# Two adjacency matrices laid out node by node, the five source chunks of a slice innermost, in a graph-network kernel

**Profile.** How to read it: one execution, slowest core, us unless ns; L and a number is a source line. 1 busy time by engine, 2 the same in 40 slices (tenths; PEclk the granted TensorE clock), 3 DMA queues, 4 the chain that set the end, 5 groups by cost and what they waited for, 6 DMA issues and landing times.

```text
span 1553.1 us, 26572 instructions
## 1 busy us (share of the span) xinstructions
PE 1225.3 (79%) x7894; PEld 893.3 (58%) x7895; DVE 796.6 (51%) x2019; ACT 780.4 (50%) x1594; POOL 778.4 (50%) x842
## 2 busy tenths in 40 slices
PE   6577777777676777777777774798859999999995
PEld 3366666666665666666566663555425555545455
DVE  3786857777686867777686785222401100000115
ACT  4487968788786877878787884000000000000011
POOL 3377777777777777777777777774000000000000
PEclk9798989999999999999898997699879999999998
DMA  9339869787797979777786889799998989797960
GB/s 280 152 56 130 116 98 132 117 118 109 110 137 108 136 112 133 106 115 109 110 130 101 123 128 138 252 395 361 365 420 326 366 308 394 280 405 281 403 228 21
DMA packets 235669, 307.19 MB, mean 198 GB/s; under 512 B 189213, under 2 KB 192561, under 8 KB 235553
## 3 DMA queue, kind: packets, MB, share of 16 engines
q1 hardware_dynamic: 206473, 278.38, 69.6%
q0 software_dynamic: 26176, 26.63, 10.0%
q10 hardware_dynamic: 2904, 0.94, 0.4%
HBM read 211.95 MB, written 93.91 MB: 197 GB/s over the span
## 4 chain that ended last, share of the span: by engine, by line
PE 38%; POOL 25%; DMA 12%; issue 12%; DVE 5%; ACT 3%; SPq 3%; ACTq 1%; DVEq 1%; POOLq 0%
POOL body L647 25%; PE ps L1591 21%; DMA body<-rel_rows,body 6%; PE ps L1515 5%; PE ps L1424 4%; DMA body<-weights_t 3%; PE ps L1434 3%; ACT body L742 2%; DVE body L1020 2%; SPq L528 2%; PE ps L1322 1%; DMA counts_t_last<-body 1%; DMA counts_t<-body 1%; PE ps L1543 1%; SPq L563 1%
## 5 line engine op out<-in xcount | busy, mean ns | idle before, releaser
L647 POOL DMA_INDIRECT body<-rel_rows,body x806 | 766.2, 951 | 245.9 <-issue 238.0
L1424 PE MATMUL ps<-body 128*128 128x175 f32 (+5 forms) x2418 | 489.7, 357 | 166.4 <-ACT body L742 154.9
L1424 PEld LDWEIGHTS ps<-body 128*128 128x128 f32 (+1 forms) x2418 | 378.8, 172 | 244.4 <-issue 193.1
L742 ACT ACTIVATE body<-body 128x175 f32<-128x175 bf16 (+3 forms) x808 | 327.5, 477 | 109.8 <-DVE body L1020 84.6
L1591 PE MATMUL ps<-body 128*64 128x375 f32 (+1 forms) x2250 | 355.4, 462 | 27.9 <-DMA body<-weights_t 27.9
L1591 PEld LDWEIGHTS ps<-body 128*64 128x64 f32 x2250 | 187.6, 136 | 187.3 <-issue 116.2
L1434 PE MATMUL ps<-body 128*128 128x65 f32 x1612 | 221.8, 284 | 63.5 <-DMA body<-rel_rows,body 55.5
L1434 PEld LDWEIGHTS ps<-body 128*128 128x128 f32 x1612 | 210.5, 203 | 88.7 <-issue 66.9
L1020 DVE TENSOR_SCALAR body<-body 128x175 bf16<-128x175 f32 (+3 forms) x808 | 245.1, 364 | 0.6 <-issue 0.6
L735 ACT COPY body<-ps 128x950 f32 x203 | 197.4, 973 | 74.3 <-DVE body L998 73.1
L773 ACT COPY y_t<-ps 128x375 f32<-128x375 f32 (+1 forms) x45 | 20.2, 449 | 317.3 <-PE ps L1591 317.3
(11 more groups left out here) (191 smaller groups left out, 434.0 us busy)
## 6 DMA issues: line engine op xcount, KB each, us to landing
body<-weights_t SPq DMA_DIRECT2D x140, 937.5 KB, 7.8
weights_t<-body SPq DMA_DIRECT2D x120, 312.5 KB
counts_t<-body SPq DMA_DIRECT2D x120, 312.5 KB
body<-counts_t SPq DMA_DIRECT2D x40, 937.5 KB, 9.1
body<-rel_rows,body POOLq DMA_INDIRECT x806, 2.5
rel_rows<-body SPq DMA_DIRECT2D x12, 1024.0 KB, 5.9
body<-weights_t_last SPq DMA_DIRECT2D x25, 312.5 KB, 3.0
weights_t_last<-body SPq DMA_DIRECT2D x5, 312.5 KB
```

Of the source, the lines that this page charges most:

```text
L647: pool.indirect_dma_start(out=gathered[:, b % 2, G * k + s, 0:F], out_offset=None, in_=y_dram[:, :], in_offset=bass.IndirectOffsetOnAxis(a ...
L742: last = act.activation(key_w[:, b, KO[s]:KO[s] + KW[s]], key_b[:, b, KO[s]:KO[s] + KW[s]], ACT.Copy, scale=e_stage[:, half, s0 + s, 2:3])
L1424: last = pe.matmul(ps[:, 2 * b + m, CH * SUB[s][0]:CH * SUB[s][1]], sel[:, b, s, :], key[:, b, KO[s]:KO[s] + KW[s]], start=(s == 0), stop= ...
```

**Timings so far.**

- time, median of 3: 1557.99 us
- profiled execution, its own time / span in the trace: 1554.94 / 1553.1 us
- PE, DVE, ACT, POOL busy: 79%, 51%, 50%, 50% of the span
- line 1515 (first product), PE: 450 instructions, 84.5 us, mean 488 ns
- 0 to 960 us: DMA share of the stretch 500 to 800 us: 0.82, at 120 GB/s
- 1100 to 1300 us: PE busy, DMA share: 173.26 of 200 us, 0.92 at 364 GB/s
- granted TensorE clock, mean: 0.922 of full

**Computes.**

```python
# layer 0: msg[e] = h[src[e]] @ weight[type[e]];  out = segment_sum(msg, dst)
# layer 1: agg = segment_sum(x[src], dst) / max(deg, 1);  out = concat(agg, x) @ W.T + b
# layer 2: out = segment_sum(x[src] * edge_weight, dst)
# layer 3: spmm(x) = segment_sum(x[src] * edge_weight, dst)
#          x1 = spmm(x) ... x4 = spmm(x3); scattering differences |x1-x2|, |x2-x4|, ...
#          out = feats @ fc_w.T + bias, then PReLU
x = layernorm(x + layer0(x)); x = layernorm(x + layer1(x))
x = layernorm(x + layer2(x)); x = layernorm(x + layer3(x))
```

**Modification.** The chunk dimension of a slice (five chunks, `CI`) moves from outside the node dimension to inside it: in `stage`, in the two matrices in DRAM, and in the buffers that the products read. The DMA that stores a block now takes 625 values in one piece per partition and slice, where it took five pieces of 125. The moving operand of a product's matmul, which was three runs of 125 values side by side, is now 375 values with a step of five (20 bytes). The buffers, the number of DMAs, matmuls and copies, and their order stay. The copies out of PSUM read five values in a row instead of one. (The branch at line 1137, for edges that don't fit the frames, now adds the two matrices in two instructions.)

```diff
--- before.py
+++ after.py
@@ -172,7 +172,7 @@
         rel_sb = sb("rel_sb", [P, RELS, F])
 
 
-        stage = body.take([P, 2, CH, SD])
+        stage = body.take([P, 2, CG, SD, CI])
         stage_end = body.at
         body.restart()
         src_i, dst_i, typ_i, tmp_i, tmp2_i = [body.take([P, TG, P], I32) for _ in range(5)]
@@ -519,13 +519,13 @@
             def block_view(m, i):
                 g, b = i // GB, i % GB
                 if g == GROUPS - 1:
-                    return m[1].rearrange("a p (b c s) -> b a p c s", b=LASTB, s=BLK)[b]
-                return m[0].rearrange("g a p (b c s) -> g b a p c s", b=GB, s=BLK)[g, b]
+                    return m[1].rearrange("a p (b s) -> b a p s", b=LASTB)[b]
+                return m[0].rearrange("g a p (b s) -> g b a p s", b=GB)[g, b]
 
             def store(i, at, done):
                 for m, to in enumerate((weights_t, counts_t)):
                     for cg in range(CG):
-                        sp.dma_start(block_view(to, i)[cg], stage[:, m, CI * cg:CI * cg + CI, at:at + BLK]).then_inc(done, 16)
+                        sp.dma_start(block_view(to, i)[cg], stage[:, m, cg, at:at + BLK, :].rearrange("p s c -> p (s c)")).then_inc(done, 16)
 
             sp.sem_inc(blk_free, 2)
             sp.wait_ge(tables_ready, 1)
@@ -731,9 +731,9 @@
                 act.sem_inc(act_passed, 1)
                 act.wait_ge(evicted, f + 2)
                 act.sem_inc(act_passed, 1)
-                frame = ps[:, 2 * b:2 * b + 2, 0:FC].rearrange("p m (d c) -> p m c d", c=CH)[:, :, :, 1:FW]
-                act.copy(stage[:, :, :, bass.ds(q + 1, FW - 1)], frame)
-                act.copy(stage[:, 0, :, bass.ds(q2 + 1, FW - 1)], frame[:, 0, :, :]).then_inc(evicted, 1)
+                frame = ps[:, 2 * b:2 * b + 2, 0:FC].rearrange("p m (d g c) -> p m g d c", g=CG, c=CI)[:, :, :, 1:FW, :]
+                act.copy(stage[:, :, :, bass.ds(q + 1, FW - 1), :], frame)
+                act.copy(stage[:, 0, :, bass.ds(q2 + 1, FW - 1), :], frame[:, 0, :, :, :]).then_inc(evicted, 1)
 
             def frame_sums(f, b, half, s0):
                 q, q2, _ = frame_values(act, f)
@@ -973,7 +973,7 @@
             link(v.tensor_scalar(tab_flag[:, :], t_x[:, 0:1], 0.0, None, ALU.is_gt))
             v.sem_inc(flag_ready, 1)
 
-            v.memset(stage[:, :, :, FW:FW + 1], 0.0).then_inc(added, 1)
+            v.memset(stage[:, :, :, FW:FW + 1, :], 0.0).then_inc(added, 1)
             v.wait_ge(added, 1)
             v.wait_ge(acc_made, 3)
             v.sem_inc(dsel_ready, 1)
@@ -993,10 +993,10 @@
                 v.sem_inc(dve_passed, 1)
                 v.wait_ge(win_done, f + 3)
                 v.wait_ge(evicted, f + 2)
-                a = stage[:, :, :, bass.ds(q, 1)].rearrange("p m c o -> p m (c o)")
-                v.tensor_tensor(a, a, ps[:, 2 * b:2 * b + 2, 0:CH], ALU.add)
-                v.tensor_copy(stage[:, 1, :, bass.ds(q2 + 1, FW - 1)],
-                              ps[:, 2 * b + 1, 0:FC].rearrange("p (d c) -> p c d", c=CH)[:, :, 1:FW]).then_inc(added, 1)
+                a = stage[:, :, :, bass.ds(q, 1), :].rearrange("p m g o c -> p m g (o c)")
+                v.tensor_tensor(a, a, ps[:, 2 * b:2 * b + 2, 0:CH].rearrange("p m (g c) -> p m g c", c=CI), ALU.add)
+                v.tensor_copy(stage[:, 1, :, bass.ds(q2 + 1, FW - 1), :],
+                              ps[:, 2 * b + 1, 0:FC].rearrange("p (d g c) -> p g d c", g=CG, c=CI)[:, :, 1:FW, :]).then_inc(added, 1)
 
             def block_out(i, half, col, frames=KF):
                 v.wait_ge(turned, i + 2)
@@ -1117,7 +1117,7 @@
                     cum = range_of(v, tab_cum, i, 2 * TILES)
                     v.wait_ge(x_stored, STORE * i + 1)
                     v.sem_inc(dve_passed, 1)
-                    v.memset(stage[:, :, :, FW:FW + XW * XJ], 0.0).then_inc(x_reset, 1)
+                    v.memset(stage[:, :, :, FW:FW + XW * XJ, :], 0.0).then_inc(x_reset, 1)
                     v.wait_ge(x_reset, i + 4)
                     v.sem_inc(dve_passed, 1)
                     with v.If(n > 0):
@@ -1133,8 +1133,10 @@
                                 v.tensor_scalar(x_key_w[:, :], x_key_b[:, :], e_all[:, bass.ds(t, 1), 2], None, ALU.mult).then_inc(x_keyw_ready, 1)
                                 v.wait_ge(x_done, at + 1)
                                 v.wait_ge(x_added, at + 1)
-                                a = stage[:, :, :, FW + XW * j:FW + XW * j + XW]
-                                v.tensor_tensor(a, a, ps[:, 0:2, 0:XC].rearrange("p m (d c) -> p m c d", c=CH), ALU.add).then_inc(x_added, 1)
+                                for m in range(2):
+                                    a = stage[:, m, :, FW + XW * j:FW + XW * j + XW, :]
+                                    last = v.tensor_tensor(a, a, ps[:, m, 0:XC].rearrange("p (d g c) -> p g d c", g=CG, c=CI), ALU.add)
+                                last.then_inc(x_added, 1)
                             v.wait_ge(x_scat, cum + trip + 2)
                             v.wait_ge(x_scat_added, cum + trip + 1)
                             a = acc[0:PC, bass.ds(i, 1), :].rearrange(FLAT)
@@ -1506,13 +1508,13 @@
                 g, cg = FIRST_ORDER[n]
                 blocks = LASTB if g == GROUPS - 1 else GB
                 pe.wait_ge(landed[n % CG], 16 * (n // CG) + 16)
-                m = ring[:, n % CG, :].rearrange("p (b c d) -> p b c d", b=GB, d=BLK) if blocks == GB else \
-                    ring[:, n % CG, 0:LASTB * SL].rearrange("p (b c d) -> p b c d", b=LASTB, d=BLK)
+                m = ring[:, n % CG, :].rearrange("p (b d c) -> p b d c", b=GB, d=BLK) if blocks == GB else \
+                    ring[:, n % CG, 0:LASTB * SL].rearrange("p (b d c) -> p b d c", b=LASTB, d=BLK)
                 ends = (0, FIRST_C) if cg < CG - 1 else (FIRST_C, CH)
                 for ci in range(CI):
                     c = cg * CI + ci
                     o = ps[F * (c % 2):F * (c % 2) + F, g % 2, 0:blocks * BLK].rearrange("p (b d) -> p b d", d=BLK)
-                    last = pe.matmul(o, x1[:, c, :], m[:, :, ci, :], start=(c < ends[0] + 2), stop=(c >= ends[1] - 2))
+                    last = pe.matmul(o, x1[:, c, :], m[:, :, :, ci], start=(c < ends[0] + 2), stop=(c >= ends[1] - 2))
                 last.then_inc(slice_used, 1)
 
 
@@ -1584,11 +1586,11 @@
                         n = STREAM.index((g, cg))
                         pe.wait_ge(landed[n % CG], 16 * (GROUPS + len(STREAM) // CG * (k - 1) + n // CG) + 16)
                         m = ring[:, n % CG, 0:blocks * SL]
-                    m = m.rearrange("p (b c d) -> p b c d", b=blocks, d=BLK)
+                    m = m.rearrange("p (b d c) -> p b d c", b=blocks, d=BLK)
                     for ci in range(CI):
                         c = cg * CI + ci
                         o = ps[F * (c % 2):F * (c % 2) + F, BANK[g], 0:blocks * BLK].rearrange("p (b d) -> p b d", d=BLK)
-                        last = pe.matmul(o, x[:, c, :], m[:, :, ci, :], start=(c < 2), stop=(c >= CH - 2))
+                        last = pe.matmul(o, x[:, c, :], m[:, :, :, ci], start=(c < 2), stop=(c >= CH - 2))
                     last.then_inc(slice_used, 1)
                 pe.wait_ge(product_copied, GROUPS * k + GROUPS)
                 by_nodes(ident2[:, :], 1)
```

**Forecast.** GpSimd's gathers were taken to bound the kernel to about 1070 us, then TensorE's products without a gap. 1558 us, less 7 for the last store, plus 259 for stepped reads, gave 1810 us, range 1546 to 1930 us.

**Outcome.** Change in run time: +25.6%.

The changed kernel takes 1953.9 us (median of 4, 1952.48 to 1956.37) against 1555.13 us before (4 runs, 1552.13 to 1560.1): ratio 1.2564, 95% interval 1.2537 to 1.259. That is 399 us more, and above the range that was predicted.

What follows compares the result with a forecast made beforehand.

Steps and rivals of the forecast that it cites:

- the side: Whole kernel: slower by over 0.5%, chance 0.55; faster by over 0.5% had 0.24, within 0.5% had 0.21.
- The gathers bound the time to about 1070 us, and stores are off that path.: Before the products: 806 GpSimd gathers at 1.26 us each make 1012 us, with no store in that chain.
- The last store ends 13 us sooner, 7 us of it come through.: Last store before the products: 13 us shorter, of which the gathers let through about half, 7 us.
- TensorE's stepped read is on the path whole.: Products' matmuls: 375 moving values read with a step of 20 bytes, all added time on the path, 259 us.
- Each instruction takes 96 ns more: Products' matmuls: 259 ns for 375 values instead of 163, from ScalarE's pace of 0.69 ns a value.
- The sum.: Whole kernel: 1558 - 7 + 259 = 1810 us, with 2700 matmul instructions at 96 ns more.
- If the step undid the overlap altogether, near 1990 us.: Products' matmuls: the step ends the overlap of two matmuls, each takes 326 ns, total near 1990 us.
- The other side, TensorE streaming stepped values at full pace for 1550 us,: Products' matmuls: stepped values stream as fast as adjoining ones, only the shorter last store is left, 1550 us.

Runs made afterwards that it cites:

- the first experiments: Four kernels on one chip: long stores alone 1552.16 us; stepped reads alone 2020.75 us; matmuls ordered by half, changed kernel 2083.34 us, kernel before 1676.48 us.
- the last two: Kernel with long stores alone, its products' reads given a step of two values, 1565.27 us, or four values, 1945.59 us; one run each.

**Why the prediction was wrong: the side held, the price of the step was half the real one.**

The main cause of the outcome: TensorE reads its moving operand 2.1 times slower when the f32 values lie 20 bytes apart. With the reads alone made stepped, layout and stores as before, the five products were busy for 732.2 us, as in the changed kernel (732.1), against 355.4 us; with the reads alone put back, the changed kernel took 1552 us.

- **The gathers bound the time to about 1070 us, and stores are off that path.** It held only in part. Beside the change GpSimd was busy for 766.2 us before and 765.8 after, and the last gather started at 1068.4 and 1068.3 us, though the DMA share from 500 to 800 us went from 0.82 to 0.36. But in the changed kernel TensorE was busy for 140.0 of the 140 us from 960 to 1100 us, so from the last store on it bound the time, and the gathers no longer did. In a later run of the kernel before with the stepped reads alone, its stores short, the build waited 45.5 us for blocks to be stored, the last store landed at 1018.4 us and the last gather started at 1099.1 us.
- **The last store ends 13 us sooner, 7 us of it come through.** Both sizes were off. The store landed at 954.3 us instead of 974.7, 20.4 us sooner, and in the changed kernel nearly all of that came through: the first product started at 970.1 us instead of 990.4, with no idle time of TensorE behind it. With long stores and adjoining reads the first product started as early (970.6 us), but TensorE then waited 14.2 us for gathered rows, and the five products started only 2.9 us sooner (1114.3 against 1117.2 us). That kernel took 1552.16 us against 1555.13 beside the change, which is too little to tell from the spread. Against the kernel before on its own chip, 1603.07 us, it gained 3.1%, probably by waits for blocks like those of the point above. The term was small next to 399 us.
- **TensorE's stepped read is on the path whole.** Right for the five products: they run nearly without a gap, and their loss of 351.4 us is their added busy time (376.7) less the waits, mostly for loads, that vanished (25.1).
- **Each instruction takes 96 ns more: the step that failed.** The estimate took ScalarE's pace for adjoining bf16 values, 0.69 ns a value, as what TensorE would do for single f32 values, with one value at a time shared by the two overlapping streams: 259 ns for 375. Measured were 348 ns an instruction against 163, 185 ns more. The pace of another engine was no measure of this, and the two streams didn't share one pace. With the order of the matmuls changed so that some run alone, the runs showed each stream slowed by itself: a lone instruction went from 315 to 667 ns, 0.84 to 1.78 ns a value, and a pair took no longer than that. A pair of 666 ns is 333 ns each at best, and most of the measured 348.
- **The sum.** 2700 matmul instructions at 96 ns gave +259 us. At 185 ns they would give 500 us, but 300 of them have only 125 columns, and the six products became busy for 449.3 us more (376.7 in the five, 72.6 in the first). Of these, 25.1 us took the place of waits and 25.5 us were made up before the five products began, 20.3 of them by the earlier start of the first. That leaves 398.7 us, the measured 399.
- **"If the step undid the overlap altogether, near 1990 us."** The prediction named this as the worst case and left it out of the range. Its total is near the measured 1954 us, but its mechanism is not: the overlap stayed, and both partners became twice as long. With no row for the price of a stepped read, the doubling belonged inside the range.
- **The other side, TensorE streaming stepped values at full pace for 1550 us,** was real for a narrower step: with values 8 bytes apart the kernel took 1565 us.

The Trainium skill (SBUF — State Buffer, Specifications) puts SBUF in lines of 16 bytes that need at least two hits each for full bandwidth. These runs agree, but for a small cost: with values 8 bytes apart two share a line and an instruction takes 5% longer, with 16 and 20 bytes each has its own line and it takes 2.1 times as long. The same page (Door 1: The DMA port swizzle) counts a step of four f32 values as free. The run with 16 bytes contradicts that, at 342 ns an instruction against 163, and the measurement decides.

**What to carry to other kernels.**

Before a layout is turned round to make transfers longer, look at who reads it most: here 250 stores were made cheaper, nearly all of them off the path, and 2700 matmul instructions on the path paid for it. Let the moving operand of an f32 matmul run over adjoining values, or at most every second one (a step of three was not measured). A kernel whose products run without a gap has nothing to hide such a cost behind. A row for the very access is worth more than the pace of another engine. Where none exists, the range should hold a doubling of the instructions' time.

**What the runs showed of the hardware that was not expected.**

- **The cost has an edge.** In TensorE's moving operand, f32 values 8 bytes apart cost 5% an instruction (172 ns against 163), 16 bytes apart 110% (342 ns) and 20 bytes 113% (348 ns).
- **Streams don't share the loss.** Two stepped matmuls that write the two halves of the PSUM partitions run together in 666 ns, and one alone takes 667.
- **The length of the pieces decides what the DMA engines spend.** The same 278.38 MB of the hardware queue took 69.6% of 16 engines' span (1553.1 us) with stores in pieces of 500 bytes, and 47.5% (of 1549.6 us) with pieces of 2500 bytes and equal reads: 1081 us against 736. In the changed kernel it was 39.1% of 1951.7 us, 763 us. The page of the kernel before and that of the long stores alone:

```profile
q1 hardware_dynamic: 206473, 278.38, 69.6%
```
```profile
q1 hardware_dynamic: 78473, 278.38, 47.5%
```

  The Trainium skill (DMA: Bandwidth & Descriptors, Specifications) asks for at least 512 bytes a transfer for line rate. The share above agrees with its direction, and no run here shows the mechanism that it names.
- **The same kernel before took 1555 us beside the change, 1603 us on the chip of the first experiments and 1598 us (one run) on that of the last two.** The kernel with long stores took 1552 us where the kernel before took 1603. Traces of two kernels with short stores from that chip show waits for blocks to be stored of 45.5 and 37.8 us, against 3.5 us in the profile beside the change. What made the transfers slower there was not measured.
